# q and k in two row halves, row maxima turned by transposes, values six steps behind: a four-layer transformer stack on eight cores

## The chip, the cores and the metric

The kernel runs on the 8 cores of one Trainium2 chip. The metric is device time in microseconds (us) of the slowest core, the median of several executions. The eight cores share no data while they run: two cores work on one sequence of the batch of four, and each computes what it needs of the other half itself. TensorE (PE in the rows, PEld for its weight loads) multiplies, VectorE (DVE) and ScalarE (ACT) do elementwise work, GpSimd (POOL) splits weights, and SyncE (SP) issues most DMAs.

## The reference

`x` is (4, 512, 256) in fp32 and goes through four conditioned transformer layers, each of attention and a perceptron with 1,024 hidden units:

- Layer 0: RMS norm and FiLM, one attention head over 256 channels, GELU.
- Layer 1: layer norm with scale, shift and gate from the condition, 16 query heads of 16 channels over 4 key/value heads, GELU.
- Layer 2: the same with 16 full heads, gains and biases on q, k and v, GELU (tanh form).
- Layer 3: 16 heads, a distance matrix times a factor per head is subtracted from the scores, a mask, GELU (tanh form).

```python
q = (h @ wq.T).reshape(b, n, HKV, REP, HD)
...
scores = jnp.einsum('bqgrh,bkgh->bgrqk', q, k) * (1.0 / np.sqrt(HD))
a = jax.nn.softmax(scores, axis=-1)
out = jnp.einsum('bgrqk,bkgh->bqgrh', a, v).reshape(b, n, d)
...
scores = scores - torus_dist[:, None, :, :] * torus_scale[None, :, None, None]   # layer 3
scores = jnp.where(pad, NEG_INF, scores)
```

## The kernel before, in words

**Precision.** Products that need fp32 accuracy are made of three fast products (type fp32r), with each operand split in a high and a low part. For the 16-channel heads of layers 1 to 3 the three terms are stacked along the contraction instead: `q_ring` and `k_ring` hold 16 rows of a high part, 16 rows of the other part, and 16 of a third combination (48 rows, `KR`), so one product gives a score. The rings are filled by DMAs from `stage`, where the projections' results lie: `load_k` and `load_q` (SyncE's queue, L349 to L356) issue three DMAs each for one half of the tokens (256 of 512), one for each group of 16 rows; in layer 3 `load_q3` issues q's from ScalarE's queue.

**Rows of the rings.** All products of the rings contract over 128 rows. In rows 48 to 127 k has selector rows, ones and zeros copied once from DRAM (`sel_rows`, L374, ahead of the first k), and q is cleared by a memset on GpSimd (L524) before its 48 rows are filled. Four of q's rows (`SHIFT`, 64 to 67) take the negated row maxima, so that a score comes out shifted by its maximum and the exponential needs no bias.

**Attention of layers 1 and 2** (`attention`, four heads a group, four groups, two halves of queries, so eight groups of eight units). TensorE, VectorE and ScalarE each walk the same list of 76 steps in order. At step s there is: a *peak* (`peak`, L708 in the first half of the queries, L716 in the second), a product with queries as rows whose only use is its row maximum, reduced by VectorE (L1429, L1436); eight steps (`LEAD`) behind, a *turned score* (`turned_scores`, L755) with keys as rows, of which ScalarE takes the exponential (`exp`, L1090) into `probsT`; four steps (`LAGV`) behind that, for every two units, the products with the values (`values`, L768), on four groups of 32 columns. When a group's maxima are complete, `turn_shift` (L740) turns them by four small products with the identity, ScalarE copies the result to `shift` (`keep_shift`, L1083), and SyncE spreads it over the group's heads in the ring (`spread_shift`, L362). When a group's values are done, ScalarE takes them out (L1097), TensorE turns them (L780), VectorE takes the reciprocals of the denominators (L1448) and widens them to 32 columns each (`rec_x`, L1450), TensorE turns these back (L787), VectorE multiplies (L1462) and TensorE adds the group's part of the output projection (L815). 12 of the 64 peaks come ahead of the loop; eight of these stand between the projections of the two halves of the tokens.

**Attention of layer 3** (`attention3`): 32 units of one head and 128 queries. TensorE makes a score of 512 columns (`scores3`, L853); VectorE adds the scaled distance and takes the maximum (L1509); ScalarE takes the exponential; TensorE transposes it (`turn3`, L861); ScalarE or VectorE copies it out; after eight units TensorE makes the group's 32 value records in one go (`values3`, L880).

**Dummies.** `keep_warm` (L581) makes products of a matrix of ones that nobody reads; each shows as two records. `WARM` holds their numbers.

**What sets the order.** Each engine's instructions run in the written order; semaphores connect them. TensorE has three PSUM banks for peaks (`PK`), two for turned scores (`TS`) and one for values, shifts and more (`OB`). `probsT` has eight buffers.

Of the kernel before, what the change touches and what calls it, by code (L numbers as in the profile page):

```python
# [22 lines left out]
F32 = mybir.dt.float32  # L23
# [23 lines left out]
SHIFT = 2 * Q4  # L47
MASK_BIG = 2.0 ** 100
# [35 lines left out]
LAGV = 4  # L84
STEPS = U + LEAD + LAGV
NORM_AT, QKV_AT = 3, 5
WARM = (16, 8, 3, 6, 4, 4, 8, 5)
# [4 lines left out]
LAG3N = 4  # L92
# [28 lines left out]
SPREAD_AT = {gg: DTR_AT[gg] + 2 for gg in DTR_AT}  # L121
# [3 lines left out]
def blocks_kernel(nc, x_in, cond_in, ada_w, ada_b, vecs, rows_in, gate_rows_in, gain_rows_in, wqkv, wo0, wo, w1, w2, dist_in,  # L125
                  tscale, mask, sel, identity, out):
    sel_scr = nc.dram_tensor("sel_rows", (P - KR + GH, GH * N), F32, kind="Internal").ap()
    mask_scr = nc.dram_tensor("mask_bias", (1, N), F32, kind="Internal").ap()

    with ExitStack() as ctx:  # L130
# [14 lines left out]
        def sem(name):  # L145
# [19 lines left out]
        q_ring = sb("q_ring", [P, 2, H, NC], F32R)  # L165
        ada_rest = sb_at(q_ring_at, "ada_rest", [P, DT, P * (NADA - ADA_TILES[0])])
        k_ring_at = top[0]
        k_ring = sb("k_ring", [P, H, N], F32R)
        ada_first = sb_at(k_ring_at, "ada_first", [P, DT, P * ADA_TILES[0]])
        probs0 = sb_at(k_ring_at + 8 * KB, "probs0", [P, NT, N])  # L170
        probsT0 = sb_at(k_ring_at + 16 * KB, "probsT0", [P, NT, N])
        ada_rows = sb_at(k_ring_at + 24 * KB, "ada_rows", [P, 2, N])
        gain_rows = sb_at(k_ring_at + 28 * KB, "gain_rows", [P, 3, D])
# [5 lines left out]
                   sb_at(q_ring_at + 16 * KB, "probsT3_1", [P, GH, NT, NC])]  # L179
# [39 lines left out]
        shift = sb("shift", [P, NC], F32R)  # L219
# [17 lines left out]
                 "consts_set q_cleared cond_cleared cond_formed ada_summed ada_kept ada_turned ada_biased gates_summed gates_linked gates_set gates_ready "  # L237
# [36 lines left out]
        def head_parts(at, c):  # L274

            return stage[:, at, :, toks(c)].bitcast(F32)
# [33 lines left out]
        def _(sp):  # L310
# [16 lines left out]
            sp.dma_start(sel_scr, sel).then_inc(S["sel_kept"], 16)  # L327
# [20 lines left out]
            def load_k(l, c):  # L348
                for r, part, ready in ((0, 0, "k_rounded"), (2, 0, "k_rounded"), (1, 1, "k_split")):  # L349
                    sp.wait_ge(S[ready], seq(l, c))  # L350
                    sp.dma_start(k_ring[HD * r:HD * (r + 1), :, toks(c)].bitcast(F32), head_parts(2 + part, c)).then_inc(k_loaded[c], 16)

            def load_q(l, c):
                for r, part, ready in ((0, 0, "q_rounded"), (1, 0, "q_rounded"), (2, 1, "q_split")):
# [10 lines left out]
            def zero_row(rows, n):  # L365
                return sel_scr[0:1, 0:GH * NC].unsqueeze(1).broadcast_to([rows, n, GH * NC])
# [1376 lines left out]
```

## Time and profile before

| | |
|---|---|
| median of 3 executions | 475.43 us (473.62 to 476.56) |
| the profiled execution | 475.69 us |
| span of its slowest core (core 4) | 473.9 us, 7388 instructions |
| spans of the eight cores | 468.0 to 473.9 us |
| medians of the two dies | 472.0 us at clock 0.910; 472.3 us at 0.909 |
| busy: TensorE products, weight loads | 381.5 us (81%), 303.2 us (64%) |
| busy: VectorE, ScalarE, GpSimd | 272.1, 217.9, 156.4 us |
| DMA | 34.55 MB in 14,223 packets |

The span is from the first to the last instruction of the slowest core. The stages follow one another on it: layer 0 to about 100 us, layer 1 to 231, layer 2 to 370, layer 3 to the end. A clock is the share of full speed that TensorE was granted; it has two levels in these rows, 1 (2.4 GHz) and 0.5 (1.2 GHz), and a slice between them holds both.

### The profile page before, as it was taken

The numbers are of one execution on the slowest core, as the hardware profiler recorded it, in microseconds if no ns is written. First come the engines' busy times: TensorE is split into PE (matmuls) and PEld (weight loads), VectorE is DVE, ScalarE is ACT, GpSimd is POOL, SyncE is SP. The second block draws the span as 40 slices with busy tenths as digits, with TensorE's granted clock in tenths as the row PEclk, the third lists the DMA queues.
The fourth block names the chain that finished last, engine by engine and source line by source line (L and its number), as shares of the span: only waits on it lengthen the run. The fifth ranks groups of instructions, "written<-read, shape, count | busy, mean of one in ns | idle before, by whom it ended". The sixth has DMA issues, their size and how long they took to land. (4 is left out here: it accounts for less than half of the span.)

```text
span 473.9 us, 7388 instructions; the slowest of 8 cores (468.0 to 473.9 us)
## 1 busy us (share of the span) xinstructions
PE 381.5 (81%) x2758; PEld 303.2 (64%) x2758; DVE 272.1 (57%) x611; ACT 217.9 (46%) x464; POOL 156.4 (33%) x240
## 2 busy tenths in 40 slices
PE   7789869956589999998938589999999807877767
PEld 6678558855466666587938466665688705545466
DVE  1842695535467766446526667775266606988342
ACT  3374321510136566744603156558645205967333
POOL 0893593000026501913011048106450105655010
PEclk9799995996759999999968589999999965979999
DMA  7996000891863400000471942200000697000000
GB/s 202 325 313 185 0 1 0 190 143 23 100 125 106 143 3 3 3 12 0 53 83 30 104 137 90 71 3 6 1 9 1 75 117 230 2 1 0 1 0 24
DMA packets 14223, 34.55 MB, mean 73 GB/s; under 512 B 1626, under 2 KB 10459, under 8 KB 12444
## 3 DMA queue, kind: packets, MB, share of 16 engines
q1 hardware_dynamic: 13372, 33.29, 32.6%
q10 hardware_dynamic: 816, 0.79, 1.6%
q8 instruction: 22, 0.36, 0.3%
q14 instruction: 13, 0.11, 0.1%
HBM read 24.90 MB, written 0.95 MB: 55 GB/s over the span
## 5 line engine op out<-in xcount | busy, mean ns | idle before, releaser
L1090 ACT ACTIVATE probsT<-ps 128x512 f32<-128x512 f32 x128 | 70.0, 594 | 38.4 <-PE ps L755 37.5
L428 POOL TENSOR_TENSOR rstd<-veps,neg_half 128x2 f32<-128x2 f32 x15 | 10.5, 700 | 165.8 <-DVE veps L1319 142.0
L1429 DVE TENSOR_REDUCE neg_part<-ps 128x2 f32<-128x512 f32 x64 | 41.2, 685 | 36.3 <-PE ps L708 36.3
L755 PE MATMUL ps<-q_ring,k_ring 128*128 128x256 f32 x256 | 53.5, 301 | 4.3 <-DMA q_ring<-shift 3.6
L708 PE MATMUL ps<-k_ring,q_ring 128*128 128x256 f32 x128 | 32.6, 387 | 29.7 <-issue 17.4
L1436 DVE TENSOR_REDUCE neg_max<-ps 128x1 f32<-128x512 f32 x64 | 42.6, 686 | 19.7 <-PE ps L716 19.7
L755 PEld LDWEIGHTS ps<-q_ring,k_ring 128*128 128x128 f32 x256 | 45.0, 199 | 11.9 <-ACT probsT L1090 4.6
L1151 ACT ACTIVATE hid_hi<-ps,vec 128x256 fp32r<-128x256 f32 x56 | 26.5, 474 | 50.0 <-PE ps L923 50.0
L708 PEld LDWEIGHTS ps<-k_ring,q_ring 128*128 128x128 f32 x128 | 25.7, 268 | 35.7 <-issue 18.4
L458 POOL TENSOR_TENSOR w_lo<-w,w_hi 128x256 fp32r<-128x256 f32 x64 | 47.4, 772 | 0.0
L1030 ACT ACTIVATE h_hi<-hf 128x256 fp32r<-128x256 f32 x30 | 12.5, 418 | 62.1 <-DVE hf L1339 61.6
L768 PE MATMUL ps<-probsT,v_aug 128*32 128x256 f32 x512 | 40.5, 391 | 0.7 <-ACT shift L1083 0.7
L1558 DVE TENSOR_TENSOR hid_lo<-ps,hid_hi 128x256 fp32r<-128x256 f32 x56 | 23.4, 422 | 30.1 <-ACT ps L1152 30.1
L923 PE MATMUL ps<-h_hi,w_hi 128*128 128x256 f32 x112 | 34.9, 311 | 7.0 <-DVE hid_lo L1558 6.2
L934 PE MATMUL ps<-w_hi,hid_hi 128*128 128x256 f32 x112 | 33.0, 295 | 2.6 <-DVE hid_lo L1558 2.6
L1119 ACT ACTIVATE probs<-probs,neg_max 128x512 f32<-128x512 f32 x32 | 23.1, 722 | 25.0 <-DVE neg_max L1509 25.0
L1509 DVE CUSTOM_DVE_ANT_0 probs<-dist_h,ps 128x512 f32<-128x512 f32 x32 | 21.3, 675 | 20.8 <-PE ps L853 20.8
L934 PE MATMUL ps<-w_lo,hid_hi 128*128 128x256 f32 x112 | 32.3, 289 | 0.0
L934 PE MATMUL ps<-w_hi,hid_lo 128*128 128x256 f32 x112 | 32.3, 288 | 0.0
L923 PE MATMUL ps<-h_lo,w_hi 128*128 128x256 f32 x112 | 32.1, 287 | 0.0
L923 PE MATMUL ps<-h_hi,w_lo 128*128 128x256 f32 x112 | 32.1, 287 | 0.0
L853 PE MATMUL ps<-k_ring,q_ring 128*128 128x512 f32 x32 | 17.3, 554 | 15.8 <-DMA k_ring<-stage 14.6
(160 smaller groups left out, 977.1 us busy)
## 6 DMA issues: line engine op xcount, KB each, us to landing
w<-in_w SPq DMA_DIRECT2D x8, 1024.0 KB, 10.2
k_ring<-stage SPq DMA_DIRECT2D x18, 256.0 KB, 7.0
ada_rest<-in_ada_w SPq DMA_DIRECT2D x1, 3584.0 KB, 30.2
w_qkv<-in_wqkv SPq DMA_DIRECT2D x4, 768.0 KB, 7.6
q_ring<-stage SPq DMA_DIRECT2D x12, 256.0 KB, 11.4
k_ring<-sel_rows SPq DMA_DIRECT2D x1, 2560.0 KB
w_o<-in_wo SPq DMA_DIRECT2D x3, 512.0 KB, 3.6
rows<-in_rows SPq DMA_DIRECT2D x1, 1152.0 KB, 16.3
```

What stands on the lines that cost most here:

```text
L458: last = TT(lp, wp, hp, ALU.subtract)
L708: last = mm(ps[:, bank, NC * j:NC * (j + 1)], q_ring[:, 0, i, P * qt:P * (qt + 1)], k_ring[:, i, toks(half)], start=True, stop=True)
L755: last = mm(ps[:, TS[u % 2], NC * j:NC * (j + 1)], k_ring[:, i, P * kt:P * (kt + 1)], q_ring[:, c, i, :], start=True, stop=True)
L768: last = mm(ps[Q4 * j:Q4 * (j + 1), OB, 0:NC], v_aug[:, kt, gg % G * GH + j, :], probsT[:, (u + j // 2) % PT, NC * (j % 2):NC * (j % 2 + 1 ...
L923: last = mm(ps[:, PK[f % 2], 0:NC], w[:, t, P * f:P * (f + 1)], a[:, c, t, :], start=(k == 0), stop=(k == len(terms) - 1))
L934: last = mm(ps[:, MLP_BANK[c], D * i:D * (i + 1)], a[:, f % RING, tok], w[:, f, :], start=(f == 0 and k == 0 and i == 0), stop=(f == FT - ...
L1090: A(probsT[:, u % PT, :], ps[:, TS[u % 2], :], ACT.Exp).then_inc(S["exp_done"], 1)
L1119: A(probs3[:, u % P3, :], probs3[:, u % P3, :], ACT.Exp, bias=neg_max3[:, u:u + 1], scale=-1.0, accum_out=den3[:, u % CT, u // CT:u // CT ...
L1151: A(hid_hi[:, f % RING, :], ps[:, PK[f % 2], 0:NC], GELU[l], bias=b)
L1429: V.tensor_reduce(neg_part[:, half, g, qt, 2 * pair:2 * (pair + 1)], ps[:, bank, :].rearrange("p (j n) -> p j n", j=2), AX.X, ALU.max, neg ...
L1436: V.tensor_reduce(neg_max[:, gg, qt, j:j + 1], ps[:, bank, :], AX.X, ALU.max, negate=True).then_inc(S["max_done"], 1)
L1558: TT(hid_lo[:, f % RING, :], ps[:, PK[f % 2], 0:NC], hid_hi[:, f % RING, :], ALU.subtract).then_inc(S["hid_split"], 1)
```

## The change

- q and k lie in two halves of the 128 rows: even heads' 48 rows from row 0, odd heads' from row 64 (`ring_rows`). A ring has 8 heads along its free dimension instead of 16. Products contract over 48 rows (peaks) or 49 (scores: one row holds ones in k and the shift in q), in one of the halves, and consecutive peaks and scores change halves.
- Each ring load is two DMAs of half the size instead of one; a shift is two DMAs of one row each. The selector rows, q's memset and its zero rows are gone; k's row of ones is 8 KB of `one_row` in DRAM, read for both halves.
- The row maxima are turned by two transposes (`turn`) instead of four products.
- ScalarE widens the reciprocals (`spread_rec`) for all groups but a layer's last; `SPREAD_AT` is one step later.
- `LAGV` is 6 (78 steps). Shifts are turned at steps 5, 9, 13, 21, 29, ... 53 instead of 5, 9, 19, 27, 35, ... 59.
- Dummies: 38 (layer 1) and 30 (layer 2) instead of 6 ahead of the first early peaks; 15 ahead of the second wait for k; one in each of the first eight steps; 54 ahead of layer 3's scores.
- Layer 3's values come in four parts, at four consecutive steps, and are taken out three steps later.

```diff
-LAGV = 4
+LAGV = 6
-WARM = (16, 8, 3, 6, 4, 4, 8, 5)
+WARM = (16, 8, 3, {1: 38, 2: 30}, 4, 4, 8, 5)
+WARM_SECOND = 15
+WARM_LAST = 54
+LAG3V = NT - 1
-LAG3N = 4
+LAG3N = 7
-SPREAD_AT = {gg: DTR_AT[gg] + 2 for gg in DTR_AT}
+SPREAD_AT = {gg: DTR_AT[gg] + 3 for gg in DTR_AT}
...
+        def ring_rows(r, n):
+            return slice(HALF_P * r, HALF_P * r + n)
...
             def load_k(l, c):
-                for r, part, ready in ((0, 0, "k_rounded"), (2, 0, "k_rounded"), (1, 1, "k_split")):
+                for n, part, ready in ((0, 0, "k_rounded"), (2, 0, "k_rounded"), (1, 1, "k_split")):
                     sp.wait_ge(S[ready], seq(l, c))
-                    sp.dma_start(k_ring[HD * r:HD * (r + 1), :, toks(c)].bitcast(F32), head_parts(2 + part, c)).then_inc(k_loaded[c], 16)
+                    for r in range(2):
+                        at = HALF_P * r + HD * n
+                        sp.dma_start(k_ring[at:at + HD, :, toks(c)].bitcast(F32), head_parts(2 + part, r, c)).then_inc(k_loaded[c], 16)
...
-                sp.dma_start(q_ring[SHIFT:SHIFT + GH, c, GH * g:GH * (g + 1), :].bitcast(F32),
-                             shift[SHIFT:SHIFT + GH, :].bitcast(F32).unsqueeze(1).broadcast_to([GH, GH, NC])).then_inc(S["shift_set"], 16)
+                for r in range(2):
+                    at = HALF_P * r + KR
+                    sp.dma_start(q_ring[at:at + 1, c, 2 * g:2 * (g + 1), :].bitcast(F32),
+                                 shift[r:GH:2, :].bitcast(F32)).then_inc(S["shift_set"], 16)
...
-            pool.wait_ge(S["ada_summed"], 2)
-            nc.gpsimd.memset(q_ring[:].bitcast(F32), 0.0).then_inc(S["q_cleared"], 1)
...
-                    mm(ps[:, bank, :], q_ring[:, 1, i, P * qt:P * (qt + 1)], k_ring[:, i, :], start=True, stop=True).then_inc(S["peak_ready"], 1)
+                    gg, e = p // GU, p % GU
+                    r, qt, i = e % 2, e // 2 % 2, gg % G * 2 + e // 4
+                    mm(ps[:, bank, :], q_ring[ring_rows(r, KR), 1, i, P * qt:P * (qt + 1)], k_ring[ring_rows(r, KR), i, :],
+                       start=True, stop=True).then_inc(S["peak_ready"], 1)
...
-                    last = mm(ps[SHIFT:SHIFT + GH, OB, NC + P * qt:NC + P * (qt + 1)], neg_max[:, gg, qt, :], ident[:], start=True, stop=True)
+                    last = turn(ps[0:GH, OB, NC + P * qt:NC + P * (qt + 1)], neg_max[:, gg, qt, :], ident[:])
...
-                gg, kt, pair = u // GU, u % GU // 2, u % 2
-                c = gg // G
+                gg, kt, r = u // GU, u % GU // 2, (u + 1) % 2
+                c, rows_r = gg // G, ring_rows(r, KR + 1)
...
-                    i = gg % G * GH + 2 * pair + j
-                    last = mm(ps[:, TS[u % 2], NC * j:NC * (j + 1)], k_ring[:, i, P * kt:P * (kt + 1)],
-                              q_ring[:, c, i, :], start=True, stop=True)
+                    i = gg % G * 2 + j
+                    last = mm(ps[:, TS[u % 2], NC * j:NC * (j + 1)], k_ring[rows_r, i, P * kt:P * (kt + 1)],
+                              q_ring[rows_r, c, i, :], start=True, stop=True)
...
+                keep_warm(TS[0], WARM_SECOND)
+                pe.wait_ge(k_loaded[1], 96 * l)
                 for s in range(STEPS):
+                    if s < LEAD:
+                        keep_warm(TS[0], 1)
...
+                keep_warm(TS[0], WARM_LAST)
...
+                    k = (u + 1) % GU
+                    if GU - 1 <= u < U3 + NT - 1 and k < NT:
+                        g = (u + 1) // GU - 1
+                        values3(g, k)
...
+            def spread_rec(l, gg):
+                act.wait_ge(S["rec_ready"], group(l, gg))
+                A(rec_x[:, gg % 2, :, :].rearrange("p i (j e) -> p i j e", j=GH),
+                  rec[:, gg % 2, :, :].unsqueeze(3).broadcast_to([P, CT, GH, Q4]), ACT.Identity).then_inc(S["rec_spread"], 1)
```

## Rows read from the trace of the kernel before

**Rows 1.** The page: busy time of each engine; TensorE's clock in 40 slices, in tenths.

```profile
PE 381.5 (81%) x2758; PEld 303.2 (64%) x2758; DVE 272.1 (57%) x611; ACT 217.9 (46%) x464; POOL 156.4 (33%) x240
PEclk9799995996759999999968589999999965979999
```

**Rows 2.** Timeline, layer 0: start us, us, what [idle before <-releaser]

```profile
71.77 1.22 PE L603 MATMUL ps<-ada_rows,ones 32*128 32x256 f32 x2 [4.97 <-DVE gates L1295]
62.76 7.50 DVE L1268 TENSOR_SCALAR par<-ada 128x2 f32<-128x2 f32 x1
70.27 0.16 DVE L1277 SCALAR_TENSOR_TENSOR par<-ada,vec 128x2 f32<-128x2 f32 x1
63.31 6.92 POOL L524 MEMSET q_ring<- 128x8192 f32 x1
```

**Rows 3.** Windows: length, busy time of each engine (x count), clock, DMA share, GB/s

```profile
71.77:81.04 9.27, 9.27 (x35) 7.74 (x36) 5.14 (x11) 2.35 (x6) 3.36 (x5) 0.50 0.00 0
```

**Rows 4.** DMA issues: tile, queue, count, KB each, median us from issue to landing

```profile
k_ring<-stage SPq DMA_DIRECT2D x18, 256.0 KB, 7.0
q_ring<-stage SPq DMA_DIRECT2D x12, 256.0 KB, 11.4
k_ring<-sel_rows SPq DMA_DIRECT2D x1, 2560.0 KB
```

**Rows 5.** Timeline, layer 1's ring loads and waits: SyncE's queue, then TensorE

```profile
93.34 2.00 SPq L351 DMA_DIRECT2D k_ring<-stage  x3
99.89 1.50 PE L581 MATMUL ps<-ones 128*128 128x128 f32 x12
110.76 1.62 PE L708 MATMUL ps<-k_ring,q_ring 128*128 128x256 f32 x6 [9.37 <-issue]
129.10 3.57 PE L708 MATMUL ps<-k_ring,q_ring 128*128 128x256 f32 x12 [4.87 <-DMA k_ring<-stage]
```

**Rows 6.** Windows in layer 1, before and behind those waits

```profile
90.00:93.30 3.30, 3.30 (x30) 3.30 (x29) 1.17 (x3) 1.95 (x5) 0.00 (x0) 1.00 1.03 218
99.30:108.30 9.00, 2.09 (x18) 1.90 (x17) 1.86 (x6) 0.00 (x0) 0.69 (x1) 0.82 1.12 128
137.18:142.40 5.22, 5.22 (x22) 4.40 (x23) 2.39 (x5) 2.77 (x5) 2.79 (x4) 0.50 0.09 32
```

**Rows 7.** Timeline of TensorE, steps with peaks and scores, layer 1

```profile
165.97 0.60 PE L740 MATMUL ps<-ident,neg_max 128*4 128x128 f32 x4
166.50 0.50 PE L716 MATMUL ps<-k_ring,q_ring 128*128 128x512 f32 x1
166.84 0.40 PE L755 MATMUL ps<-q_ring,k_ring 128*128 128x256 f32 x2
167.07 0.40 PE L716 MATMUL ps<-k_ring,q_ring 128*128 128x512 f32 x1
...
167.63 0.64 PE L768 MATMUL ps<-probsT,v_aug 128*32 128x256 f32 x8
168.21 0.44 PE L780 MATMUL ps<-ident,va 128*128 128x128 f32 x2
168.40 0.47 PE L716 MATMUL ps<-k_ring,q_ring 128*128 128x512 f32 x1
```

**Rows 8.** Windows: eight steps with peaks; the stretch without peaks, layer 1

```profile
165.97:174.44 8.47, 8.47 (x72) 5.73 (x68) 5.88 (x12) 5.10 (x11) 0.00 (x0) 1.00 0.01 2
183.45:197.90 14.45, 13.68 (x128) 8.17 (x127) 6.75 (x18) 12.23 (x25) 10.40 (x18) 1.00 0.02 3
```

**Rows 9.** Layer 3: timeline, first score; chain that ended last, third values (start, us)

```profile
393.75 2.35 PE L853 MATMUL ps<-k_ring,q_ring 128*128 128x512 f32 x4 [14.57 <-DMA k_ring<-stage]
436.32 3.49 PE ps L880 x32
```

**Rows 10.** Windows: around the second block of values, layer 3

```profile
423.00:429.00 6.00, 5.86 (x47) 3.56 (x40) 2.96 (x7) 2.07 (x6) 1.95 (x4) 0.75 0.00 0
```

**Rows 11.** Timeline of VectorE: the widened reciprocals of a group

```profile
152.45 0.40 DVE L1450 COPY rec_x<-rec 128x256 f32<-128x256 f32 x1
```

More of the change, by code:

```diff
@@ L218, in blocks_kernel @@
         neg_part = sb("neg_part", [P, 2, G, CT, GH])
-        shift = sb("shift", [P, NC], F32R)
+        shift = sb("shift", [GH, NC], F32R)
         neg_max0 = sb("neg_max0", [P, NT])
@@ L704, in peak @@
                     half, m = HALVES_ORDER[p]
-                    g, pair, qt = m // GM, m % GM // CT, m % CT
+                    g, r, qt = m // GM, m % 2, m % GM // 2
+                    rows_r = ring_rows(r, KR)
                     for j in range(2):
-                        i = GH * g + 2 * pair + j
-                        last = mm(ps[:, bank, NC * j:NC * (j + 1)], q_ring[:, 0, i, P * qt:P * (qt + 1)], k_ring[:, i, toks(half)],
+                        i = 2 * g + j
+                        last = mm(ps[:, bank, NC * j:NC * (j + 1)], q_ring[rows_r, 0, i, P * qt:P * (qt + 1)], k_ring[rows_r, i, toks(half)],
                                   start=True, stop=True)
@@ L1056, in round_q, with load_q3 @@
                     round_part(l, c, 0, Q_BANK[c], "q", HEAD_SCALE if l == 1 else -HEAD_SCALE)
-            def load_q3(part, rows, ready):
+            def load_q3(part, parts, ready):
                 act.wait_ge(S[ready], seq(LAST, 0))
-                for r in rows:
-                    act.dma_start(q_ring[HD * r:HD * (r + 1), 0, :, :].bitcast(F32), head_parts(part, 0)).then_inc(q_loaded[0], 16)
+                for n in parts:
+                    for r in range(2):
+                        at = HALF_P * r + HD * n
+                        act.dma_start(q_ring[at:at + HD, 0, :, :].bitcast(F32), head_parts(part, r, 0)).then_inc(q_loaded[0], 16)
             def exp0(i):
@@ L1112, in attention @@
                         keep_shift(l, TURN_AT.index(s))
+                    for gg in DTR_AT:
+                        if s == DTR_AT[gg] + 1:
+                            spread_rec(l, gg)
                     if s == H_AT:
@@ L1132, in attention3 @@
             def attention3():
-                for s in range(U3 + LAG3T + LAG3E + 2):
+                for s in range(U3 + LAG3T + LAG3E + 2 + LAG3V):
                     u = s - LAG3T
@@ L1448, in spread_rec @@
                 V.reciprocal(rec[:, gg % 2, :, :], den).then_inc(S["rec_ready"], 1)
+                if l < LAST and gg < 2 * G - 1:
+                    return
                 dve.wait_ge(S["rec_ready"], n)
```

144 lines of the change are left out of this document (70 added, 74 removed).

## The prediction

> **What bounds the kernel now.** I read the page's first two parts, then TensorE's idle times by line, its timeline, and the table of windows around each long gap. No engine is busy for the whole span: TensorE has 81%, and its clock is near half in several slices [rows 1]. So the span is a chain of stages with different limits.
>
> *Layer 0, MLP.* TensorE stands 4.97 us before a small product that waits for VectorE, and VectorE spends 7.50 us on an operation on 128x2 elements, of which a later one takes 0.16. In that stretch GpSimd clears q_ring, a memset of 6.92 us; VectorE's operation ends with it [rows 2]. Behind the gap TensorE runs at half clock: 35 matmuls in 9.27 us [rows 3], where attention has 72 in 8.47 at full clock [rows 8].
>
> *Between projections and attention (layers 1 to 3).* TensorE waits for q and k to land in their rings. In layer 1 there are 2,560 KB of selector rows ahead of them [rows 4], still moving when k is issued at 93.34 [rows 5, 6]; then q and k, six pieces of 256 KB, move at 128 GB/s with the DMA engines full [rows 4, 6]. TensorE fills 1.5 us with dummies and stands 9.37 us; the second half of the tokens costs 4.87 us more [rows 5], and the first steps behind it run at half clock [rows 6]. Layer 2 repeats this without the selector rows.
>
> *Attention of layers 1 and 2.* With peaks beside scores TensorE is full, 8.47 of 8.47 us for eight steps; VectorE has 5.88, ScalarE 5.10 [rows 7, 8]. Once the peaks are over, ScalarE is busy 12.23 of 14.45 us and is near to being the limit [rows 8].
>
> *Layer 3.* TensorE waits 14.57 us for k. Then VectorE and ScalarE pace it, except where 32 value products come in one block, of 3.49 us in the third group [rows 9]; around the second block VectorE works 2.96 of 6 us [rows 10].
>
> **The change, part by part**, against the profiled execution's own 475.69 us (its span 473.9 and 1.8 around it), which lies 0.3 above the median, 475.43.
>
> *a. No memset.* VectorE's parameter operations no longer wait 7 us, so the 4.97 us go. The clock then should not fall: at the 0.118 us a matmul of full attention steps [rows 8] the 35 would take 4.1 us instead of 9.27. Four of them are gate products of 256 columns in full fp32 (the cold one in rows 2 lasts 1.22 for two), so I count 5.2. Gain 4.97 + 4.1 = 9.0. Bounds: 4.97 if something else cools the clock, 10.1 at the plain rate. GpSimd's next work waits for VectorE anyway and moves with it.
>
> *b. No selector rows; 38 dummies instead of 6.* Without the 2,560 KB, q and k start to move at 93.34 and take 1.57 MB / 128 GB/s = 12.3 us, to 105.6; before, 2.4 us passed from the last full window (108.3) to the first peak, so 108.0. The dummies end later: 38 are 76 matmul records; 12 records took 1.50 with a tail of about 0.1, so 76 take 9.1, from 99.89 to 109.0 [rows 5, 6]. The first peak starts 110.76 - 109.0 = 1.7 us earlier: the dummies, not the DMA, are late next. Bounds 0 and 3.0.
>
> *c. The warm clock.* The 22 matmuls after the second wait take 5.22 us cold [rows 6]; warm they would take 2.6, but six reductions on VectorE at 0.62 each (5.88 busy in eight steps, less 0.9 of small operations [rows 8]) hold the stretch to 3.7: I take 1.2 of the 1.5. The early peaks, the transposes and the first projection products before it are cold too: 1.0, estimated at half of some 2 us of matmuls. For two layers 4.4; bounds 0 and 6. The 15 dummies of the second wait (30 records, 3.5 us) fit into its 4.87, and one a step fits beside a reduction.
>
> *d. Row halves.* A peak on rows 0 to 63 and a score on rows 64 to 127 write other banks and adjoin in the order, so they can overlap. In the tokens' second half a peak is one product of 512 columns (0.24 to the next) and a score two of 256 (0.23) [rows 7]: each step loses 0.235, eight steps 1.88. Against this: (1) two steps hold six weight loads, and the closest pairs of load and product in the rows, the transposes, are 0.095 apart: 0.57 where overlap would give 0.47. Loads to the other half may overlap, so +0.2 of 0.4 in eight steps. (2) Shifts', denominators', reciprocals' and projections' products become changes of array shape; a peak behind values takes 0.34 instead of 0.24, so four are +0.4. (3) The shift's four products (0.53 to the next) become two transposes (0.19): -0.34 [rows 7]. Sum 8.47 - 1.88 + 0.2 + 0.4 - 0.34 = 6.85, above VectorE (5.88 less rec_x's 0.40) and ScalarE (5.10 + 0.40) [rows 8, 11]. Saved 1.6 x 4 groups x 2 layers = 12.9. Earlier, where a peak is two products of 256 in one half, only the inner pair overlaps: 0.23 in two steps, 0.7 a layer. Without peaks 0.117 in two steps, for twenty score units 1.2, of which ScalarE leaves 0.8 (12.23 + three rec_x + waits = 13.6, against 14.45 [rows 8]). Together 12.9 + 1.4 + 1.6 = 15.9; bounds 0 (no overlap) and 21 (shape changes and loads free).
>
> A rule speaks against part of this. The rows price a change of shape at 0.1 [rows 7]. The Trainium skill ("TensorEngine Tiling (Array Packing)", Key Properties) says that changing the tiling mode drains the engine, while changing the tile does not. Its page "TensorE: Matmul & The Clock Gate" (Measured speedup vs the span model) has four row tiles at 3.07 times one, 77% of ideal. As an estimate from that page, two halves at 77% would take 0.31 instead of 0.24 a step, and the sum would end near 442.
>
> *e. Layer 3.* Value blocks are cut into four parts between steps. VectorE's 3.04 idle us around the second block go [rows 10], and about 3.0 of the 3.49 in the third, behind which the last scores wait [rows 9]; 0.3 more for a warm start after 54 dummies (12.9 us in the 14.57): 6.3. Bounds 2 and 8. The last block has nothing left beside it.
>
> *Costed at nothing.* q and k become twice the DMAs of half the size, with the same 1 KB runs: SP needs 0.65 us for each (three took 2.00 [rows 5]), 7.8 for twelve, hidden under 12.3 of transfer; without that cover 3.9 a stage. ScalarE's three issues become six, 2 us before it rounds the second k; the DMA engines have a backlog then; uncovered it is 1 us. A shift is two issues, +0.65, with three steps of slack for the first and up to six more for later groups; on SP only weight loads stand behind it. Values two steps later: probsT has eight buffers. ScalarE's new wait for the reciprocal holds the next exp; VectorE computes it in the same step, so 0.3 us at most. Layer 3's scores and transposes change shape each step (+0.2), where TensorE has slack.
>
> Sum 9.0 + 1.7 + 4.4 + 15.9 + 6.3 = 37.3; 475.7 - 37.3 = **438 us**.
>
> **Rivals.**
> 1. *The halves do not run together* (0.17). No row shows two row groups at once. Against: eight value products on four column groups fit into 0.58 [rows 7]. Then d is the shifts' gain less the shape changes, about nothing: 438 + 15 = 453.
> 2. *The gap in layer 0 stays* (0.08), because memset and stall are only neighbours. Against: 63.31 + 6.92 = 70.23 and 62.76 + 7.50 = 70.26 [rows 2]. 438 + 9 = 447.
> 3. *Layer 3's blocks are not the cause* (0.08): with shape changes in each step TensorE paces it. 438 + 6 = 444.
> 4. *More comes off* (0.10): d 21, c 6, b 3 give 430. Faster ring loads would add little, since the dummies hold TensorE: 14.57 - 12.9 = 1.7 us in layer 3.
> 5. *Slower* (0.03): pieces for 16 rows, twice as many, move at a lower rate. SP's 30 pieces of 256 KB [rows 4], 7.9 MB, take 61 us at 128 GB/s, nearly all ahead of a waiting TensorE. It decides where they take 37 us more, below 128 x 61/98 = 80 GB/s; at half rate 438 + 61 = 499. Against: runs of 1 KB and 16 destination rows are as before.
> 6. Several small misses, none of them above alone: 445 to 450, at the far end 472 (0.09).
>
> **Numbers.** The forecast has 0.45. Under 1% (5 us) this kernel's measurement can't be told from no change. Rivals 1, 2 and 3 together give 453 + 9 + 6 = 468, still faster by over 1%: faster 0.95, the same 0.02 (the end of 6), slower 0.03 (5). The range goes from 430 less 3 for the best of a and e to rival 1 plus 1: 427 to 454.
>
> **What would show it.** a: no VectorE operation above 1 us near 63, the clock full from 60 to 95. b: the first peak about 11 us earlier, right behind the dummies. c: full clock from there to the end of layer 2's attention. d: a peak and the next score start under 0.05 us apart in the timeline, eight steps in 6.9 us; starts still 0.23 apart mean rival 1. e: no block of 32 value products, and VectorE without a gap over 1 us until its last reduction. It would be wrong with a ring piece that takes over 15 us to land, or a clock of one half inside attention.

## The result, and the profile after

The change makes the kernel slower: 493.93 us, median of four runs (491.77 to 495.48), against 476.0 (473.62 to 477.09) for the kernel before on the same chip. The ratio is 1.036, 95% interval 1.030 to 1.042. The forecast was 438 us, faster. In some executions, of the kernel before too, the cores of one die show a lower clock and the time is longer; the ratios leave such executions out, and for no_memset and old_dummies below, where most were of this kind, the fastest execution stands beside the median.

The page of the kernel after, its slowest core (core 7): the span, TensorE's busy time, and TensorE's clock in 40 slices of 12.3 us, in tenths of full speed.

```profile
span 491.8 us, 7992 instructions; the slowest of 8 cores (476.3 to 491.8 us)
...
PE 442.1 (90%) x3038; PEld 324.1 (66%) x3038; DVE 265.7 (54%) x597; ACT 221.9 (45%) x478; POOL 147.1 (30%) x239
...
PEclk9899999999599999999587557999999965555899
```

TensorE, at 81% before [rows 1], is now busy 90% of a longer span, and the low digits have moved. Before, they stood in and behind waits. Now a long run of them stands in the attention of layer 2 and another in that of layer 3. Windows of the kernel after, core 7 (from:to, length, busy time and count of each engine, then clock, DMA share, GB/s):

```profile
57.00:123.00 66.00, 60.96 (x462) 54.87 (x462) 38.96 (x100) 17.76 (x41) 10.68 (x14) 1.00 0.41 57
126.00:135.00 9.00, 9.00 (x66) 5.28 (x62) 6.70 (x11) 5.80 (x12) 5.29 (x12) 0.50 0.63 205
152.61:160.69 8.08, 7.76 (x71) 4.21 (x68) 5.65 (x11) 5.38 (x12) 0.00 (x0) 1.00 0.01 4
265.00:303.00 38.00, 38.00 (x215) 19.92 (x214) 19.18 (x34) 18.42 (x37) 16.57 (x28) 0.51 0.23 77
398.00:457.00 59.00, 58.15 (x218) 29.70 (x217) 36.63 (x88) 33.39 (x81) 22.93 (x36) 0.50 0.00 1
```

For 38 us and for 59 us TensorE works without a pause worth the name and has one half of its clock (1.2 instead of 2.4 GHz). In layer 3 that makes it the bound, and on other cores too: from 390 to 450 us the clock of cores 0, 2 and 3 is 0.62, 0.62 and 0.60, and their layer 3 takes 112 us as in the table below. Core 7's timeline there (start, us, line, out<-in): a score on 49 rows, then four transposes, a step in 1.76 us, 32 of which are 56 us.

```profile
399.98 0.79 PE L864 MATMUL ps<-k_ring,q_ring 49*128 49x512 f32 x1
400.69 1.12 PE L872 MATMUL ps<-ident,probs 128*128 128x128 f32 x4
401.74 0.79 PE L864 MATMUL ps<-k_ring,q_ring 49*128 49x512 f32 x1
```

The front of the kernel did what was forecast. There is no gap at the gate products, and the first peak stands right behind the dummies:

```profile
63.08 0.69 PE L608 MATMUL ps<-ada_rows,ones 32*128 32x256 f32 x2
...
90.40 8.65 PE L586 MATMUL ps<-ones 128*128 128x128 f32 x76
98.97 0.74 PE L714 MATMUL ps<-k_ring,q_ring 48*128 48x256 f32 x6
```

In attention at full clock (the third window above) a peak and a score do start together, yet eight steps take 8.08 us, not 6.85:

```profile
151.61 0.50 PE L722 MATMUL ps<-k_ring,q_ring 48*128 48x512 f32 x1
...
152.04 0.64 PE L775 MATMUL ps<-probsT,v_aug 128*32 128x256 f32 x8
152.61 0.38 PE L746 MATMUL ps<-ident,neg_max 128*4 128x128 f32 x2
152.92 0.50 PE L722 MATMUL ps<-k_ring,q_ring 48*128 48x512 f32 x1
152.93 0.62 PE L762 MATMUL ps<-q_ring,k_ring 49*128 49x256 f32 x3
153.27 0.39 PE L722 MATMUL ps<-k_ring,q_ring 48*128 48x512 f32 x1
...
153.87 0.64 PE L775 MATMUL ps<-probsT,v_aug 128*32 128x256 f32 x8 [0.21 <-ACT shift L1101]
...
158.62 1.13 PE L822 MATMUL ps<-w_o,va 128*128 128x256 f32 x4
159.69 0.50 PE L722 MATMUL ps<-k_ring,q_ring 48*128 48x512 f32 x1
```

A pair takes 0.35 to the next pair (152.92 to 153.27) and 0.43 to the values behind it (151.61 to 152.04). The two transposes of a shift take 0.31 to the next pair (152.61 to 152.92), and four projection products 1.07. The values behind the first two pairs wait 0.21 for ScalarE's copy of the shift, and in the window TensorE is busy for 7.76 of the 8.08 us.

The half clock does not begin in the first eight steps on this core. In layer 2 these steps, peaks over 48 rows and dummies in turn, run at full clock (the window from 255 to 261 us); then the first score waits 1.38 us for its shift, and 2 us behind its start the clock is one half:

```profile
255.00:261.00 6.00, 6.00 (x32) 4.17 (x31) 4.35 (x8) 0.70 (x2) 0.00 (x0) 1.00 0.33 36
263.13 0.51 PE L762 MATMUL ps<-q_ring,k_ring 49*128 49x256 f32 x4 [1.38 <-DMA q_ring<-shift]
```

In layer 1 of cores 1, 2, 5 and 6 the clock falls earlier, at 117 to 121 us, in the first eight steps themselves.

**Where the time is by layer.** The stamps are SyncE's first issue of k in each layer and the issue of the output. The table has the medians over the eight cores of one execution of each kernel, in us; the last five kernels are experiments that come below.

| kernel | until k of layer 1 | layer 1 | layer 2 | layer 3 |
|---|---|---|---|---|
| before | 91.4 | 138.5 | 140.1 | 99.1 |
| after | 83.6 | 138.7 | 146.6 | 112.3 |
| whole_rows_zeros | 83.8 | 132.2 | 136.8 | 94.2 |
| whole_rows_old_dummies | 82.2 | 133.1 | 136.9 | 93.6 |
| halves_paired | 84.5 | 138.3 | 142.7 | 94.2 |
| halves_alone | 82.1 | 135.4 | 140.6 | 113.1 |
| no_halves | 84.3 | 140.1 | 141.8 | 95.3 |

### The profile page after: what moved, and what is told of

It reads as the page before. It is cut to its first block, busy times and chain, and to the rows that moved or that the text cites. A ratio compares the mean times of both kernels' runs of the same rounds, so it can differ in the third digit from the quotient of the medians.

```text
span 491.8 us, 7992 instructions; the slowest of 8 cores (476.3 to 491.8 us)
## 1 busy us (share of the span) xinstructions
PE 442.1 (90%) x3038; PEld 324.1 (66%) x3038; DVE 265.7 (54%) x597; ACT 221.9 (45%) x478; POOL 147.1 (30%) x239
## 4 chain that ended last, share of the span: by engine, by line
PE 67%; DVE 14%; issue 7%; ACT 6%; DMA 3%; SPq 1%; ACTq 1%; POOL 0%; DVEq 0%; POOLq 0%
PE ps L586 8%; PE ps L775 7%; PE ps L950 6%; PE ps L872 6%; PE ps L939 5%; PE ps L762 4%; PE ps L864 4%; PE ps L634 4%; DVE h_lo L1369 3%; PE ps L822 3%; PE ps L722 3%; PE ps L714 3%; PE ps L891 3%; PE ps L809 2%; DMA x<-in_x 2%
## 5 line engine op out<-in xcount | busy, mean ns | idle before, releaser
L1108 ACT ACTIVATE probsT<-ps 128x512 f32<-128x512 f32 x128 | 71.8, 592 | 41.9 <-PE ps L762 40.6
L586 PE MATMUL ps<-ones 128*128 128x128 f32 x454 | 62.0, 293 | 3.6 <-DVE v_aug L1408 1.6
L762 PE MATMUL ps<-q_ring,k_ring 49*128 49x256 f32 x256 | 61.3, 364 | 3.3 <-DMA q_ring<-shift 2.8
L586 PEld LDWEIGHTS ps<-ones 128*128 128x128 f32 x454 | 57.4, 205 | 7.1 <-DVE stage L1380 1.8
L775 PE MATMUL ps<-probsT,v_aug 128*32 128x256 f32 x512 | 47.0, 447 | 2.1 <-ACT shift L1101 2.1
L762 PEld LDWEIGHTS ps<-q_ring,k_ring 49*128 49x128 f32 x256 | 39.8, 222 | 13.1 <-ACT probsT L1108 6.5
L465 POOL TENSOR_TENSOR w_lo<-w,w_hi 128x256 fp32r<-128x256 f32 x64 | 45.8, 746 | 0.0
L1046 ACT ACTIVATE h_hi<-hf 128x256 fp32r<-128x256 f32 x30 | 12.3, 417 | 55.4 <-DVE hf L1365 55.0
L872 PE MATMUL ps<-ident,probs 128*128 128x128 f32 x128 | 33.1, 410 | 0.8 <-ACT probsT L1155 0.8
L714 PE MATMUL ps<-k_ring,q_ring 48*128 48x256 f32 x128 | 28.2, 369 | 5.0 <-DVE neg_part L1455 3.4
L722 PE MATMUL ps<-k_ring,q_ring 48*128 48x512 f32 x64 | 31.9, 545 | 0.0
```

Of the source, the lines that this page charges most:

```text
L465: last = TT(lp, wp, hp, ALU.subtract)
L586: mm(ps[:, bank, 0:P], ones[:], ones[:], start=True, stop=True)
L714: last = mm(ps[:, bank, NC * j:NC * (j + 1)], q_ring[rows_r, 0, i, P * qt:P * (qt + 1)], k_ring[rows_r, i, toks(half)], start=True, stop=True)
L722: mm(ps[:, bank, :], q_ring[ring_rows(r, KR), 1, i, P * qt:P * (qt + 1)], k_ring[ring_rows(r, KR), i, :], start=True, stop=True).then_inc( ...
L762: last = mm(ps[:, TS[u % 2], NC * j:NC * (j + 1)], k_ring[rows_r, i, P * kt:P * (kt + 1)], q_ring[rows_r, c, i, :], start=True, stop=True)
L775: last = mm(ps[Q4 * j:Q4 * (j + 1), OB, 0:NC], v_aug[:, kt, gg % G * GH + j, :], probsT[:, (u + 1 - j % 2) % PT, NC * (j // 2):NC * (j // ...
```

## Experiments

The theories: **T1**, products over fewer than half of the rows take TensorE's clock down or keep it there. **T2**, the other new things do (many dummies, cut value blocks, a fuller TensorE). **T3**, changes of the array's shape do.

**full_rows: every ring product over 128 rows.**

```
-            return slice(HALF_P * r, HALF_P * r + n)
+            return slice(0, P)
```

> The changed kernel, with every ring product (peaks and scores of layers 1 to 3) over all 128 rows instead of 48 or 49; rows 49 to 63 and 112 to 127 of both rings are zeroed once. Left out of the computation: the scores of two heads come out added, and one head's maxima serve both. Theory T1 (products over fewer than half of the rows take the clock down): the granted clock is 0.95 or more again in the attention of layers 1 and 2 on every core, layer 3 takes about the 100 us that it took before, the two products of a step no longer overlap, and eight steps take about 8.5 us; whole kernel 450 to 460 us. Rival T2 (the clock falls because of the extra dummy products, the cut value blocks or TensorE's higher load, whatever the rows): the clock stays at 0.72 to 0.92 in attention and the time at 494 us or above, since the overlap is lost too. Rival T3 (changes of the array's shape do it): as T2 in part, for values and transposes still change shape; 475 to 494.

Measured: 453.66 us (452.03 to 455.14), ratio to before 0.951 (0.947 to 0.956). T1 holds, T2 falls: with dummies, cut values and all else in place, the clock is 0.983 to 0.991 on every core of the profiled execution. Of T3 this excludes only the changes that are left, to the values and back. Those between halves and whole rows have gone together with the halves, so that the run does not separate them from T1. Eight steps, by TensorE's timeline on core 2, from a first peak to the peak eight steps on, take 8.20:

```profile
140.29 0.50 PE L736 MATMUL ps<-k_ring,q_ring 128*128 128x512 f32 x1
140.63 0.40 PE L777 MATMUL ps<-q_ring,k_ring 128*128 128x256 f32 x2
140.87 1.03 PE L837 MATMUL ps<-w_o,va 128*128 128x256 f32 x4
...
148.49 0.50 PE L736 MATMUL ps<-k_ring,q_ring 128*128 128x512 f32 x1
```

The score starts 0.34 behind the peak that follows values. T1 had about 8.5 here. So even at full clock the halves gained only 0.12 us in eight steps, 8.20 to 8.08. TensorE is busy in all of the 8.20, and in 7.76 of the 8.08.

**full_rows_l3: only layer 3's scores over 128 rows.**

```
-                rows_r = ring_rows(i % 2, KR + 1)
+                rows_r = slice(0, P)
```

> The changed kernel, with only layer 3's scores over all 128 rows. Left out of the computation: in layer 3 the scores of two heads come out added. T1: layers 1 and 2 as in the changed kernel (mean clock 0.72 to 0.92), layer 3 with its clock back at 0.84 or more in its attention and about 15 us shorter (118 us from the issue of its k to the end, on the slowest core, down to about 102): 479 us. T2 and T3: layer 3 stays as it is, 494 us.

Measured: 479.88 us (476.29 to 488.92), ratio 1.006 (1.003 to 1.010). Layer 3 takes 94.2 us on core 4, where the changed kernel takes 112.3. This is T1's value. The one product of each step, with the change of shape that it brings, was enough to hold the whole layer at half clock.

**no_halves: the other parts on the old layout.** Its edit: the kernel before, without the memset, with the dummies, the cut values, LAGV 6 and ScalarE's reciprocals; shifts still turned by ordinary products.

```
-LAGV = 4
+LAGV = 6
...
-WARM = (16, 8, 3, 6, 4, 4, 8, 5)
+WARM = (16, 8, 3, {1: 38, 2: 30}, 4, 4, 8, 5)
```

> The kernel before, with its rings and products as they were, and the other parts of the change: no memset (rows 48 to 127 of q_ring are zeroed by a transfer), 38, 30, 15, 54 and one a step dummy products, values six steps late, ScalarE widening the reciprocals, layer 3's values in four parts; the shifts are still turned by ordinary products. T1: clock as before or better, and all but the halves' gain: 476 less the 9.0 of the memset, 4.4 of the warm clock and 6.3 of layer 3's blocks, 453 to 458 us. T2 (one of these parts takes the clock down): clock under 0.9 in the attention of layers 1 and 2, and 476 us or more.

Measured: 468.12 us (467.86 to 479.82), ratio 0.982 (0.979 to 0.984). T2 falls again: the clock is 0.967 to 0.981 in the profiled execution. It is slower than my 453 to 458 since two things are missing in it that I had left out of that sum. Selector rows still move ahead of q and k: the first score starts at 126.12 us, and at 122.71 in whole_rows_zeros (core 7 of both). And a group of eight steps takes 8.51 here, 8.19 there, which is the shift as four products instead of two transposes. In layer 2 that leaves some 2 us of the 5.0 between the two kernels without a cause.

**probe: halves alone, on TensorE only.** The tail, behind the kernel before:

```
+  for forms, n in (((full,), 120), ((lower,), 200), ((full,), 120), ((lower, upper), 100), ((full,), 120), ((lower, full), 80), ((full,), 60)):
```

> The kernel before, and behind its last transfer a tail of products on TensorE alone, all of 512 columns: 120 over 128 rows, 200 over rows 0 to 47, 120 over 128, 100 pairs of rows 0 to 47 and rows 64 to 111, 120 over 128, 80 pairs of rows 0 to 47 and 128 rows, 60 over 128. T1: 0.22 us each and clock 1.00 in the stretches over 128 rows once they have run for a while; clock one half and 0.43 us each in the stretch of rows 0 to 47; the pairs overlap, and their clock is one half or between the two levels. T2: clock 1.00 in every stretch, for TensorE never stops. T3: the clock falls only in the stretch that alternates rows 0 to 47 with 128 rows, and there each product takes about 0.2 us more than its columns.

Windows of the tail, one in each of the first four stretches and one in the sixth (core 4):

```profile
478.00:498.00 20.00, 20.00 (x89) 16.54 (x89) 0.00 (x0) 0.00 (x0) 0.00 (x0) 1.00 0.00 1
510.00:578.00 68.00, 68.00 (x161) 51.92 (x160) 0.00 (x0) 0.00 (x0) 0.00 (x0) 0.50 0.00 0
592.00:606.00 14.00, 14.00 (x64) 11.58 (x63) 0.00 (x0) 0.00 (x0) 0.00 (x0) 1.00 0.00 0
616.00:634.00 18.00, 18.00 (x162) 14.89 (x160) 0.00 (x0) 0.00 (x0) 0.00 (x0) 1.00 0.00 1
...
672.00:768.00 96.00, 96.00 (x134) 38.04 (x133) 0.00 (x0) 0.00 (x0) 0.00 (x0) 0.50 0.00 0
```

Back to back over 128 rows: clock 1.00, 0.22 us a product. Back to back over 48 rows: 0.50 for the 68 us looked at, though the engine never stops and only one shape is used. Pairs on the two halves: 1.00, and 0.11 a product, so the overlap is complete. Rows 0 to 47 in turn with 128 rows: 0.50 again, and 0.72 a product (96.00 us, 134 products). T3 is not needed for the fall under lone halves, for the second stretch has no change of shape. The pairs' full clock is more than T1 had expected.

**whole_rows_zeros: whole rows, complete.** q_ring has one slot for each head again, k_ring stays as in the change.

```
-        q_ring = sb("q_ring", [P, 2, HS, NC], F32R)
+        q_ring = sb("q_ring", [P, 2, H, NC], F32R)
...
-                        sp.dma_start(q_ring[at:at + HD, c, :, :].bitcast(F32), head_parts(part, r, c))
+                        sp.dma_start(q_ring[at:at + HD, c, r:H:2, :].bitcast(F32), head_parts(part, r, c))
...
+                    sp.wait_ge(S["ada_summed"], 2)
+                    for r, spans in ((0, ((KR, P),)), (1, ((0, HALF_P), (HALF_P + KR, P)))):
+                        for lo, hi in spans:
+                            for c in range(2):
+                                sp.dma_start(q_ring[lo:hi, c, r:H:2, :].bitcast(F32),
+                                             zero_row[0:1, 0:HS * NC].rearrange("r (j n) -> r j n", n=NC).broadcast_to([hi - lo, HS, NC])).then_inc(S["sel_loaded"], 16)
```

> The changed kernel, complete, with every ring product over all 128 rows: q_ring has a slot of its own for each head again, with its 49 rows in its half and zeros in the other, so that the two heads in a slot of k_ring don't mix; 2.6 MB of zeros are written to q_ring from 57 us on and 0.5 MB to k_ring. T1: as full_rows (453.7), since it has the same products and waits, unless the zeros are still moving when k is issued: then up to 8 us more. 453 to 460 us, clock above 0.97 on each core. A rival to T1 is that full_rows was fast because of what it left out (no clearing of row 112, heads added): then the clock here is lower and the time above 465.

Measured: 453.59 us (450.98 to 465.41), ratio to before 0.950 (0.945 to 0.956). This beats both kernels and is the version to keep. Its page:

```profile
span 452.3 us, 8007 instructions; the slowest of 8 cores (447.3 to 452.3 us)
...
PEclk9989999999989999899999999999899999999999
```

Here too the clock falls behind the wait for the first shift of layer 1, but it comes back within 4 us (core 7). The changed kernel has 0.50 from 126 to 135 us and from 265 to 303:

```profile
124.00:126.00 2.00, 2.00 (x12) 2.00 (x12) 1.86 (x5) 1.71 (x4) 0.79 (x2) 0.53 0.06 24
...
129.00:136.00 7.00, 7.00 (x67) 4.61 (x63) 5.58 (x10) 4.81 (x11) 4.12 (x10) 1.00 0.72 265
```

The other cores show the same. Read in windows of 1 us over layers 1 and 2, the clock is under 0.9 for 4 us at a time in this kernel, 7 in one case; in the changed kernel the longest such stretch of each core is 18 to 39 us. The falls are there with whole rows too; what the halves change most is how long the clock takes to return.

**probe_mixes: the kernel's mixtures, begun at full clock.**

```
+  for n, parts in ((90, (whole,)), (40, (pair, pair, value_block)), (90, (whole,)), (40, (whole, whole, whole, whole, value_block)),
+                   (90, (whole,)), (60, (half, turn_block)), (90, (whole,)), (60, (whole, turn_block)),
+                   (90, (whole,)), (40, (pair, turn_block, turn_block)), (90, (whole,)), (60, (pair, whole)), (60, (whole,))):
```

> The kernel before, and behind its last transfer a tail of products on TensorE alone: six mixes, each behind 90 products over 128 rows. Mix 1, the changed kernel's attention: twice a peak on rows 0 to 47 with two scores on rows 64 to 111, then eight value products; 40 times. Mix 2, the attention before: four products over 128 rows for these, then the eight; 40 times. Mix 3, its layer 3: a product on rows 0 to 47, then four transposes; 60 times. Mix 4: the same with 128 rows. Mix 5: a pair of halves, then eight transposes; 40 times. Mix 6: a pair, then one product over 128 rows; 60 times. If what takes the clock down is the share of time in which a lone half or a change of shape leaves the array partly empty: mix 2 and 4 keep 1.00; mix 3 falls to one half; mix 6 and mix 1 fall at times, mix 5 less. If only lone halves count and changes of shape do not, mix 1, 5 and 6 keep 1.00. Times at full clock: mix 1 about 1.5 us a turn (0.24 + 0.24 + 0.57 and two changes of 0.2), mix 2 1.5, mix 3 0.24 + 0.35 + 0.4 = 1.0, mix 4 0.6, mix 5 0.24 + 0.7 + 0.4 = 1.3, mix 6 0.24 + 0.22 + 0.4 = 0.85.

My expectation for mixes 3, 1 and 6 failed: windows inside all six show a clock of 1.00. Here are mixes 1 and 3 (core 1), and a turn of mix 1 on the timeline:

```profile
504.00:552.00 48.00, 48.00 (x637) 27.21 (x637) 0.00 (x0) 0.00 (x0) 0.00 (x0) 1.00 0.01 2
...
696.00:744.00 48.00, 48.00 (x237) 28.41 (x237) 0.00 (x0) 0.00 (x0) 0.00 (x0) 1.00 0.00 0
```

```profile
520.80 1.07 PE L1039 MATMUL ps<-probsT,v_aug 128*32 128x256 f32 x16
521.80 0.50 PE L1030 MATMUL ps<-k_ring,q_ring 48*128 48x512 f32 x1
...
522.14 0.39 PE L1030 MATMUL ps<-k_ring,q_ring 48*128 48x512 f32 x1
...
522.47 1.07 PE L1039 MATMUL ps<-probsT,v_aug 128*32 128x256 f32 x16
```

(A block here was 16 records of values, twice the kernel's.) A pair with its three products takes 0.34, not the 0.235 of its columns. That is 0.11 a product, near the 0.095 between the closest loads of [rows 7]. It fits three weight loads in a row that do not overlap, but no run here varies the number of loads alone, so this is not shown. A turn of mix 3 takes 1.02 us (first products at 713.98 and 715.00), one of mix 4, its twin over 128 rows, 0.67 (782.90 and 783.57). Two changes of shape thus cost 0.35.

**probe_cold: the same mixtures behind a pause.** This had to explain why the kernel is cold where the mix, begun warm, is not.

```
+            def idle(i):
+                mm(ps[:, 7, :], q_ring[:, 0, 0, 0:P], k_ring[:, 0, :], start=True, stop=True).then_inc(S["tail_at"], 1)
+                gaps[0] += 1
+                pe.wait_ge(S["gap_over"], gaps[0])
```

> The kernel before, and behind its last transfer a tail on TensorE alone in which each mix starts behind a stretch of about 6 us without any product (ScalarE's three operations on 2,048 columns), and each is followed by 90 products over 128 rows: products over 128 rows (90); pair, pair, four value products as in attention (60); four products over 128 rows and the values (40); a product on rows 0 to 47 and four transposes, layer 3's step of the changed kernel (60); the same over 128 rows (60); pairs (120); and last, without an empty stretch ahead, a product on rows 0 to 47 and a dummy in turn (80). In probe_mixes every mix kept clock 1.00 when it began there, yet the changed kernel spends 38 and 60 us at one half with TensorE never idle. If a mix with halves keeps a full clock but does not regain it once it is cold: the mixes over 128 rows are back at 1.00 after some us, as the plain products are, while the two with halves stay at 0.50 much longer, perhaps for their whole 60 turns. If the mixes have nothing to do with it: all six regain the full clock in the same time.

Windows of the tail on core 2. Plain products, then mix 1 (three rows), mix 2 (a row), mix 3, mix 4, the pairs by themselves, and last the half product in turn with a dummy, which had no pause ahead of it:

```profile
500.00:503.00 3.00, 3.00 (x13) 2.38 (x13) 0.00 (x0) 0.00 (x0) 0.00 (x0) 0.89 0.00 0
...
524.00:550.00 26.00, 26.00 (x170) 13.62 (x172) 0.00 (x0) 0.00 (x0) 0.00 (x0) 0.50 0.01 1
550.00:553.00 3.00, 3.00 (x28) 1.64 (x28) 0.00 (x0) 0.00 (x0) 0.00 (x0) 0.69 0.00 0
553.00:605.00 52.00, 52.00 (x596) 28.99 (x588) 0.00 (x0) 0.00 (x0) 0.00 (x0) 1.00 0.01 1
...
639.00:642.00 3.00, 3.00 (x21) 1.48 (x14) 0.00 (x0) 0.00 (x0) 0.00 (x0) 0.74 0.00 0
...
734.00:838.00 104.00, 104.00 (x296) 58.72 (x295) 0.00 (x0) 0.00 (x0) 0.00 (x0) 0.50 0.00 0
...
870.00:873.00 3.00, 3.00 (x15) 2.64 (x14) 0.00 (x0) 0.00 (x0) 0.00 (x0) 0.55 0.00 0
...
939.00:966.00 27.00, 27.00 (x332) 27.00 (x331) 0.00 (x0) 0.00 (x0) 0.00 (x0) 0.96 0.01 2
...
992.00:1094.00 102.00, 102.00 (x213) 55.25 (x211) 0.00 (x0) 0.00 (x0) 0.00 (x0) 0.50 0.00 0
```

The plain products and both mixes over 128 rows are at full clock again some 4 to 6 us behind the pause. Mix 1, attention with halves, stays at one half for over 26 us before it comes back. Mix 3, layer 3 of the changed kernel, never came back in its 104 us. This is what the kernel's trace shows at 126 us, in the 38 us of layer 2 and in the 59 us of layer 3: a fall, on core 7 behind short waits, and mixtures that do not come out of it for a long time.

The pairs by themselves start at 936.18 behind their pause and are back at full clock some 5 us later, as fast as products over 128 rows. So are the values with products over 128 rows (mix 2). Only the two together, pairs and values, are slow (mix 1). For paired halves the number of rows is therefore not enough as a cause: the changes between halves and values take part, which is T3's side, or the share of the array that such a mixture leaves empty. These runs don't separate the two.

A half product with a dummy behind it falls from full clock to one half and stays there. The kernel's first eight steps are near to this (two half products of 256 columns to a dummy), but on core 7 they kept the full clock in layer 2, as shown above.

**halves_paired and halves_alone.** On whole_rows_zeros either form of a product can be had from the same data:

```
+            return slice(HALF_P * r, HALF_P * r + n) if halves else slice(0, P)
```

> As whole_rows_zeros (453.6), but a peak and a score that stand in the same step go over row halves, as in the changed kernel; early peaks, the first eight steps' peaks, the scores behind the last peak and layer 3 stay over 128 rows. T1 in its narrow form (only products on one half that run alone take the clock down): clock 0.97 or more on each core and 450 to 455 us, for at full clock eight steps take 8.08 against 8.20. T1 in its wide form (any product over halves, with its changes of shape, does): clock under 0.93 and 465 to 480 us. T3 (changes of shape do it): the same as the wide form.

> The opposite of halves_paired: as whole_rows_zeros, but over row halves go the early peaks, the first eight steps' peaks, the scores behind the last peak and layer 3's scores, each without a product on the other half in the same step; where a peak and a score meet, both are over 128 rows. T1 narrow: most of the loss of the changed kernel comes back, clock 0.90 or less on the slowest cores, 480 to 492 us. T1 wide and T3: about half of it, 470 to 480 us. If the loss came from the paired steps alone: 454 us.

Measured: halves_paired 472.03 us (467.74 to 474.06), ratio 0.988 (0.982 to 0.994); halves_alone 482.75 (479.43 to 509.22), ratio 1.007 (1.001 to 1.012). Against whole_rows_zeros these are 3.8% and 5.6% of the time before, 18 and 27 us; all halves together cost 40. The lone halves are the larger part, 19 us of it in layer 3 (table). But T1 in its narrow form falls: the paired halves by themselves still cost 12 us in layers 1 and 2, in line with mix 1's slow return from a pause. T1 in its wide form and T3 had forecast the same here, so the two runs don't choose between them. The clocks were not as either form had it: 0.926 to 0.966 in halves_paired (under 0.93 forecast by the wide form) and 0.908 to 0.931 in halves_alone (0.90 or less by the narrow one). The page of halves_paired has its low digits where the halves are, and that of halves_alone in layer 3:

```profile
PEclk9899999999759999899998755699999999999999
```

```profile
PEclk9999999999899999999787999999999955555899
```

**old_dummies: the change with the dummies of before.**

```
-WARM = (16, 8, 3, {1: 38, 2: 30}, 4, 4, 8, 5)
-WARM_SECOND = 15
-WARM_LAST = 54
+WARM = (16, 8, 3, {1: 6, 2: 6}, 4, 4, 8, 5)
+WARM_SECOND = 0
+WARM_LAST = 0
...
-                    if s < LEAD:
-                        keep_warm(TS[0], 1)
```

> The changed kernel with the dummy products of before: 6 instead of 38 and 30, no 15, none of one a step, no 54. T1: the attention stages keep their low clock (0.72 to 0.92 in layers 1 and 2, 0.57 to 0.83 in layer 3) and the time stays near 494 (490 to 500), for half rows do it and the dummies only warm the start. T2 (the many dummies are what makes the clock fall afterwards): clock above 0.95 in attention and 470 us or less.

Measured: 505.06 us (484.92 to 506.93), the clock 0.813 to 0.863 over the cores of the profiled execution. The fastest execution, 484.92, has 0.830 to 0.866 and lies under T1's 490 to 500 too. T2's 470 or less is out: the dummies are not what takes the clock down. Whether they help can't be said from one such execution. By layer, in medians over the cores, the profiled one takes 139.4, 145.0 and 111.7, about what the changed kernel takes (138.7, 146.6 and 112.3).

**whole_rows_old_dummies: the same edit on whole_rows_zeros.**

> whole_rows_zeros with the dummy products of before (6, and none of the 15, the one a step and the 54). Step c of the forecast gave the warm start 4.4 us and layer 3's 0.3: 458 to 459 us. If cold starts last longer without the dummies (in the kernel before, the mean clock is 0.91, in no_memset 0.92, in no_halves 0.97): 463 to 470 us. If the dummies do nothing: 454.

Measured: 452.63 us (451.81 to 463.3), ratio 0.950 (0.947 to 0.952), the same as with all dummies. First peak and first score on TensorE's timeline, core 7, with the many dummies and then with few:

```profile
98.76 0.96 PE L734 MATMUL ps<-k_ring,q_ring 128*128 128x256 f32 x6
...
122.71 0.47 PE L782 MATMUL ps<-q_ring,k_ring 128*128 128x256 f32 x2 [1.87 <-DMA q_ring<-shift]
```

```profile
97.90 1.62 PE L734 MATMUL ps<-k_ring,q_ring 128*128 128x256 f32 x6 [6.25 <-issue]
...
122.59 0.76 PE L782 MATMUL ps<-q_ring,k_ring 128*128 128x256 f32 x2 [1.47 <-DMA q_ring<-shift]
```

Without them the clock is one half from 115 to 123 us, and the first score still starts 0.12 earlier. What stands ahead of it is the landing of k, the reductions and the trip of the shifts, none of which is TensorE's.

**no_memset: that part alone.**

```
-            nc.gpsimd.memset(q_ring[:].bitcast(F32), 0.0).then_inc(S["q_cleared"], 1)
...
+                    sp.wait_ge(S["ada_summed"], 2)
+                    sp.dma_start(q_ring[KR:P, :, :, :].bitcast(F32).rearrange("r c (g j) n -> r (c g) (j n)", g=G),
+                                 zero_row(P - KR, 2 * G)).then_inc(S["sel_loaded"], 16)
```

> The kernel before without the memset: rows 48 to 127 of q_ring are zeroed by a transfer from 57 us on. By step a of the forecast 9.0 us less (467), of which part can be lost again in layer 1, where 2.6 MB of zeros and 2.6 MB of selector rows now move ahead of q and k: k is issued about 9.5 us earlier, the first peak starts 2 to 9.5 us earlier; 467 to 474. If the gap was not the memset's: 476.

Measured: 480.16 us (469.94 to 490.24) against 478.69. The fastest execution is 469.94, within the 467 to 474 expected. Its cores issue k of layer 1 at 84.3 us (median), 7.1 earlier than before, and their layers 1 and 2 take about what they took (137.7 and 139.9).

## Why the prediction was wrong

*a, no memset: right, 9.0 forecast, 7.1 measured* by no_memset. In the kernel after, the gap is gone and the clock is full from 57 to 123 us.

*b, no selector rows: right at the first peak.* It starts at 98.97, 11.8 before [rows 5], right behind the dummies. Both a and b are in that. The first score gains more from b than the 1.7 I had priced, 3.4 by no_halves against whole_rows_zeros (126.12 and 122.71).

*c, the warm clock: wrong.* Its 4.4 us are 0: whole_rows_old_dummies is as fast. I let the reductions limit one stretch of it, but charged a cold clock for work that ends in a wait for a transfer anyway. And "full clock to the end of layer 2's attention" was wrong outright.

*d, row halves: the step that turned the sign.* I took their products to run at full clock, as those of the rows before did, and priced only time in the array. Three terms failed. (1) A pair costs 0.34 to 0.43, not 0.235: the +0.2 for weight loads in eight steps should have been 0.8. (2) A change of shape costs about 0.17 to 0.2, not 0.1, and projections and transposes have one on both sides: the two transposes of a shift take 0.31 between halves and 0.14 between whole rows (full_rows, 142.86 to 143.00), four projection products 1.07 and 0.67 (140.87 to 141.54). Beside these the sum had no wait of the values for ScalarE's copy of the shift, 0.21. Of the 1.28 us a group that the sum left to the halves (1.62 less the shift's 0.34), 0.12 remains. (3) The clock, which no term had: 40 us by the difference of whole_rows_zeros and the changed kernel, 34 by the medians over the cores in the table. The Trainium skill ("TensorEngine Tiling (Array Packing)", Key Properties), which I had weighed against this step, says that a change of tiling mode drains the engine. The trace agrees in that such a change costs time, 0.17 in mix 3. I had priced the changes at 0.4 in eight steps, 3.2 us in all.

*e, layer 3: mechanism right, size 6.3 against 4.9* where the clock holds (99.1 to 94.2). VectorE's two waits of 3.04 and 3.59 us for scores, at 427.40 and 441.36 before, have become one of 1.03 in whole_rows_zeros. The 0.3 for a warm start is not seen: without the 54 dummies layer 3 takes 93.6 (whole_rows_old_dummies). Inside the change the gain is buried under 18 us of half clock.

*Costed at nothing:* twice as many ring transfers cost nothing (rival 5 did not come), q and k moved at about 130 GB/s as before [rows 6].

Rival 1 put the kernel without d's gain at 453; the sum's own terms give 454.3 (438.4 and 15.9). full_rows has 453.66 and whole_rows_zeros 453.59. That they agree is in part luck: c, too large by 4.4, stands against the shifts' transposes, which gain 0.32 a group (8.51 to 8.19), and the earlier first score. Among the rivals, the slower ending had one mechanism, a transfer rate, at 3 in 100. A cold TensorE stood only in the last sentence, as a sign and with no price. The rows could have priced it: in attention TensorE has 8.47 of work in 8.47 us [rows 8], so at half the clock each eight steps would take about as much again.

## What to carry to other kernels

Before splitting a product over row groups, ask what the clock does, not only what the array has room for. Filling the rows with zeros was the better choice here: 3.1 MB of zeros, moved once, keep the clock, and with the other parts of the change the kernel is 5% faster than it was, while the same kernel with those products over 48 rows is 4% slower. No run has a product over all 64 rows of a half, so whether that would keep the clock is open. The many dummies bought nothing here; look first at whether a transfer or another engine ends the wait that they fill. And probe a mixture both from a warm and from a cold start.

## What was not expected of the hardware

- TensorE never idle, on products over 48 rows: clock 0.50 for the 68 us looked at. The Trainium skill ("TensorE: Matmul & The Clock Gate", Part 1: The HAM clock gate) has the two levels, 1.2 and 2.4 GHz, which the rows show, and calls the state of the slow one idle. Here it is not: the engine is busy in all of it.
- Whether a mixture runs at full clock depends on where it starts: score on 48 rows and four transposes, 1.00 for 48 us when begun warm, 0.50 for 104 us when begun behind a pause.
- Two products on the two halves overlap fully (0.11 us each, 512 columns) and keep the clock. With three weight loads the pair takes 0.34. Pairs alone regain the clock some 5 us behind a pause; pairs with value products between them take over 26.
